# Masks and second copy of x loaded in eight pieces each, zeros multiplied in the tail, x let in three chunks ahead

## The diff under test

The masks come in eight pieces of two groups through two buffers, and each is loaded after chunk 6, 8, 16, 24, ... 56. `natural` comes in eight pieces, one behind each of the chunks 52 to 59. The load of `mid` moves from behind chunk 1 to behind chunk 2, and the constants that it feeds move one step on. AHEAD goes from 4 to 3. Rounds of four bf16 matmuls of zeros (`idle_round`, 512 columns) are put in the last couple, after the spreading of step 64, and ahead of `pool_last`.

```diff
-AHEAD = 4
+AHEAD = 3
...
-MASK_PIECES = ((0, 4), (4, 10), (10, GROUPS))
-MASK_AFTER = (6, 10, 14)
+MASK_GROUPS = 2
+MASK_PIECES = GROUPS // MASK_GROUPS
+MASK_BUF = 2
+MASK_AFTER = (6,) + tuple(MASK_GROUPS * BATCH * p for p in range(1, MASK_PIECES))
+SECOND_CONSTANTS_AT = 2
...
+NATURAL_PIECES = 4
+NATURAL_FROM = 52
...
             def load_masks(p):
-                first, end = MASK_PIECES[p]
-                sp.wait_ge(mask_zeroed, p + 1)
+                if p < MASK_BUF:
+                    sp.wait_ge(mask_zeroed, p + 1)
+                else:
+                    sp.wait_ge(unshifted, MASK_GROUPS * (p - MASK_BUF + 1))
+                first = MASK_GROUPS * p
...
+            def load_natural(half, piece):
+                first, rows = sum(LOADED[:half]), LOADED[half]
+                users = LAST_USERS // NATURAL_PIECES
+                at = half * LAST_USERS * D + piece * users * D
+                sp.wait_ge(pooled, NATURAL_AFTER)
+                sp.dma_start(natural_sb[0:rows, at:at + users * D],
+                             natural[first:first + rows, piece * users * D:(piece + 1) * users * D]).then_inc(in_natural, 16)
             for i in range(CHUNKS):
                 load_x(i)
-                if i == 1:
+                if NATURAL_FROM <= i < NATURAL_FROM + 2 * NATURAL_PIECES:
+                    load_natural(*divmod(i - NATURAL_FROM, NATURAL_PIECES))
+                if i == 2:
                     sp.dma_start(mid_sb[:, :], mid).then_inc(in_mid, 16)
...
-            pooled_by_then = NATURAL_AFTER
-            sp.wait_ge(pooled, pooled_by_then)
-            first = 0
-            for half in range(2):
-                rows = LOADED[half]
-                sp.dma_start(natural_sb[0:rows, half * LAST_USERS * D:(half + 1) * LAST_USERS * D],
-                             natural[first:first + rows, :]).then_inc(in_natural, 16)
-                first += rows
...
+            def idle_round(b):
+                for c in range(TILES):
+                    nc.tensor.matmul(bank[b][TILE * c:TILE * (c + 1), :], idle_w[:, :], idle_x[:, :], start=True, stop=True)
...
-                if i == 1:
+                if i == SECOND_CONSTANTS_AT:
                     constants_for_second()
...
                 if i == CHUNKS:
                     last_couple()
+                    idle_round(LAST_BANKS[0][0])
                     scores(LAST_GROUP)
...
+                if i == CHUNKS:
+                    for r in range(2):
+                        idle_round(7)
+            idle_round(7)
             pool_last()
```

More of the change, by code:

```diff
@@ L162, in penalties_at @@
     if step == 5:
-        return [0, 1]
+        return [0]
+    if step == 2 * BATCH:
+        return [1, 2]
     g, left = divmod(step, BATCH)
     return [g] if left == 0 and 2 <= g < GROUPS else []
-def mask_piece(g):
-    return max(p for p in range(len(MASK_PIECES)) if MASK_PIECES[p][0] <= g)
 def scores_at(step):
@@ L219, in pooling_program @@
         user_sel = sb("user_sel", [128, PART_ROWS, 128], bf16)
-        valid_i = sb("valid_i", [128, GROUPS, L], int32)
+        valid_i = sb("valid_i", [128, MASK_BUF, MASK_GROUPS, L], int32)
         penalty = sb("penalty", [128, GROUPS, L])
@@ L269, in pooling_program @@
         in_early, in_mid, in_later = sem("in_early"), sem("in_mid"), sem("in_later")
-        in_mask = [sem(f"in_mask{p}") for p in range(len(MASK_PIECES))]
+        in_mask = [sem(f"in_mask{p}") for p in range(MASK_PIECES)]
         x_in = [sem(f"x_in{k}") for k in range(XBUF)]
@@ L345, in load_masks @@
             def load_masks(p):
-                first, end = MASK_PIECES[p]
-                sp.wait_ge(mask_zeroed, p + 1)
-                for c in range(TILES):
-                    sp.dma_start(valid_i[TILE * c:TILE * c + USED_ROWS, first:end, :].rearrange("p g l -> p (g l)"),
-                                 masks[USED_ROWS * c:USED_ROWS * (c + 1), first * L:end * L]).then_inc(in_mask[p], 16)
+                if p < MASK_BUF:
[3 more added lines that the diff above has]
+                first = MASK_GROUPS * p
+                for c in range(TILES):
+                    sp.dma_start(valid_i[TILE * c:TILE * c + USED_ROWS, p % MASK_BUF, :, :].rearrange("p g l -> p (g l)"),
+                                 masks[USED_ROWS * c:USED_ROWS * (c + 1), first * L:(first + MASK_GROUPS) * L]).then_inc(in_mask[p], 16)
+            def load_natural(half, piece):
[5 more added lines that the diff above has]
+                             natural[first:first + rows, piece * users * D:(piece + 1) * users * D]).then_inc(in_natural, 16)
             for i in range(CHUNKS):
                 load_x(i)
-                if i == 1:
+                if NATURAL_FROM <= i < NATURAL_FROM + 2 * NATURAL_PIECES:
+                    load_natural(*divmod(i - NATURAL_FROM, NATURAL_PIECES))
+                if i == 2:
                     sp.dma_start(mid_sb[:, :], mid).then_inc(in_mid, 16)
@@ L528, in _ @@
                                         ALU.add, ALU.mult).then_inc(bias1_set, 1)
+            for b in range(MASK_BUF):
+                nc.vector.memset(valid_i[:, b, :, :], 0).then_inc(mask_zeroed, 1)
             dve.wait_ge(in_mid, 16)
@@ L550, in last_constants @@
                                             b1_cols[j], 0.5, ALU.add, ALU.mult).then_inc(far_set, 1)
-            for first, end in MASK_PIECES:
-                nc.vector.memset(valid_i[:, first:end, :], 0).then_inc(mask_zeroed, 1)
             def set_penalty(g):
-                dve.wait_ge(in_mask[mask_piece(g)], 16 * TILES)
-                nc.vector.tensor_scalar(penalty[:, g, :], valid_i[:, g, :], 0, PENALTY, ALU.is_equal, ALU.mult).then_inc(unshifted, 1)
+                p, at = divmod(g, MASK_GROUPS)
+                dve.wait_ge(in_mask[p], 16 * TILES)
+                nc.vector.tensor_scalar(penalty[:, g, :], valid_i[:, p % MASK_BUF, at, :], 0, PENALTY, ALU.is_equal, ALU.mult).then_inc(unshifted, 1)
                 dve.wait_ge(unshifted, g + 1)
@@ L624, in _ @@
             pe.wait_ge(idle_set, 2)
+            def idle_round(b):
+                for c in range(TILES):
+                    nc.tensor.matmul(bank[b][TILE * c:TILE * (c + 1), :], idle_w[:, :], idle_x[:, :], start=True, stop=True)
             for r in range(IDLE_ROUNDS):
-                for c in range(TILES):
-                    nc.tensor.matmul(bank[7][TILE * c:TILE * (c + 1), :], idle_w[:, :], idle_x[:, :], start=True, stop=True)
+                idle_round(7)
             pe.wait_ge(in_early, 16)
@@ L747, in pool_last @@
                                  start=True, stop=True).then_inc(turned_mm, 1)
-                pe.wait_ge(in_natural, 32)
+                pe.wait_ge(in_natural, 2 * NATURAL_PIECES * 16)
                 pe.wait_ge(turned, 1)
```

## What the kernel has to compute

```python
def ref(queries, x, masks, w1, b1, w2, b2, w3, b3):   # x: 2048 users, 200 positions, 128
    q = broadcast(queries[:, None, :], x.shape)
    feats = concatenate([q, x, q - x, q * x], axis=-1)      # 512 wide
    h = sigmoid(feats @ w1 + b1)                            # 80 units
    h = sigmoid(h @ w2 + b2)                                # 40 units
    scores = where(masks != 0, h @ w3 + b3, -2.0**32 + 1)
    return sum(softmax(scores, axis=1) * x, axis=1)         # 2048 x 128
```

## Where the time went without the edit

| | before |
|---|---|
| time, median of 2 runs | 157.11 us (155.87 to 158.35) |
| the profiled execution's own time | 156.41 us |
| span of the profiled execution, slowest core (core 5) | 154.6 us |
| spans of cores 0 to 7 | 152.7, 152.1, 151.6, 151.4, 151.3, 154.6, 152.2, 151.3 us |
| TensorE busy, core 5 | 142.8 us (92%) |
| TensorE busy from 26 to 134 us, core 5 | 107.88 of 108 us |
| VectorE, ScalarE, GpSimd busy | 121.8, 119.4, 121.2 us |
| DMA share and rate, 26 to 134 us | 0.72, 208 GB/s |
| DMA share and rate, 8 to 12 us | 1.00, 299 GB/s |
| granted TensorE clock, core 5 | 1.00 to 146 us, 0.90 from 146 to 148 us, 0.50 after |
| issue to landing of the two loads of `natural` | 7.8 and 11.5 us, issued at 129.8 and 130.3 us |

### Profiler output for the unedited kernel

One profiled execution on the slowest core, in us unless ns is written; L12 is line 12 of the kernel. 1 busy time (PEld: TensorE's weight loads), 2 busy tenths in 40 slices (PEclk: granted clock), 3 DMA queues, 4 the chain that ended last, 5 costly groups with the idle time before them and its releaser, 6 DMA issues.

```text
span 154.6 us, 7576 instructions; the slowest of 8 cores (151.3 to 154.6 us)
## 1 busy us (share of the span) xinstructions
PE 142.8 (92%) x2980; PEld 90.6 (59%) x2980; DVE 121.8 (79%) x618; ACT 119.4 (77%) x350; POOL 121.2 (78%) x162
## 2 busy tenths in 40 slices
PE   6679999999999999999999999999999999992780
PEld 2246687666666666666657666766666576652360
DVE  7847853797979798897979797979889797974550
ACT  3178988799888888888979799877888887980433
POOL 1999949899898989898989899898979898602130
PEclk9999999999999999999999999999999999999955
DMA  6899899887676867676666676676767777971000
GB/s 135 213 300 265 200 275 247 252 235 214 199 195 167 255 167 218 200 215 201 198 187 204 186 214 215 184 230 150 215 202 211 204 193 189 324 174 34 6 4 4
DMA packets 10508, 29.68 MB, mean 192 GB/s; under 512 B 1412, under 2 KB 1924, under 8 KB 10264
## 3 DMA queue, kind: packets, MB, share of 16 engines
q1 hardware_dynamic: 10472, 29.19, 67.2%
HBM read 29.06 MB, written 0.13 MB: 189 GB/s over the span
## 4 chain that ended last, share of the span: by engine, by line
PE 87%; DMA 5%; issue 2%; ACT 2%; SPq 1%; DVE 1%; ACTq 0%
PE bank L652 44%; PE bank L680 14%; PE bank L665 14%; PE bank L777 5%; DMA xs<-in_xT 5%; PE bank L714 4%; PE bank L718 4%; PE bank L754 2%; PE bank L693 1%; SPq L343 1%; ACT t L447 0%; ACT pooled_last L508 0%; ACT e L464 0%; PE bank L786 0%; ACT product L476 0%
## 5 line engine op out<-in xcount | busy, mean ns | idle before, releaser
L491 ACT ACTIVATE t<-bank,bias 128x200 f32<-128x200 f32 x256 | 88.6, 438 | 18.1 <-PE bank L652 17.5
L652 PE MATMUL bank<-xs,wx 128*32 128x200 f32 (+1 forms) x1536 | 78.7, 334 | 2.1 <-DMA xs<-in_xT 1.9
L600 DVE SCALAR_TENSOR_TENSOR xs<-xs,bank 128x200 f32<-128x200 f32 x236 | 68.9, 352 | 3.1 <-PE bank L777 3.0
L652 PEld LDWEIGHTS bank<-xs,wx 128*32 128x32 f32 (+1 forms) x1536 | 47.3, 105 | 29.7 <-issue 16.0
L413 POOL TENSOR_TENSOR wx<-wx_raw,w_xbc 128x320 f32<-128x320 f32 x63 | 55.5, 881 | 5.0
L403 POOL TENSOR_TENSOR wx_raw<-early_sb,later_sb 128x320 f32<-128x320 f32 x48 | 34.8, 725 | 0.0
L680 PE MATMUL bank<-t,w_rest 128*32 128x200 f32 x496 | 27.5, 332 | 0.0
L665 PE MATMUL bank<-t,mid_sb 128*32 128x400 f32 x248 | 26.8, 499 | 0.0
L447 ACT ACTIVATE t<-bank,bias 128x400 f32<-128x400 f32 x32 | 19.3, 604 | 9.6 <-PE bank L665 5.3
L385 POOL TENSOR_SCALAR part<-rest,later_sb 128x200 bf16<-128x200 f32 x15 | 11.7, 783 | 11.5 <-DVE rest L583 11.5
L680 PEld LDWEIGHTS bank<-t,w_rest 128*32 128x32 f32 x496 | 17.6, 110 | 4.3
(11 more groups left out here) (60 smaller groups left out, 87.4 us busy)
## 6 DMA issues: line engine op xcount, KB each, us to landing
xs<-in_xT SPq DMA_DIRECT2D x64, 400.0 KB, 4.3
xs<-in_natural SPq DMA_DIRECT2D x1, 1024.0 KB, 7.8
xs<-in_natural SPq DMA_DIRECT2D x1, 640.0 KB, 11.5
valid_i<-in_masks SPq DMA_DIRECT2D x8, 56.2 KB
later_sb<-in_later SPq DMA_DIRECT2D x1, 204.5 KB, 8.5
early_sb<-in_early SPq DMA_DIRECT2D x1, 194.0 KB, 2.8
valid_i<-in_masks SPq DMA_DIRECT2D x4, 37.5 KB
mid_sb<-in_mid SPq DMA_DIRECT2D x1, 112.5 KB, 6.9
```

The costliest lines, as they stand in the source:

```text
L491: last = nc.scalar.activation(t1[:, i % T1BUF, j, :], z1_of(i, n)[:, m * L:(m + 1) * L], ACT.Tanh, bias=bias1[:, j, i:i + 1], scale=0.5)
L600: nc.vector.scalar_tensor_tensor(x_of(u), x_of(u), 1.0, wide_of(q)[c][:, m * L:(m + 1) * L], ALU.mult, ALU.mult, accum_out=pooled_sb[:, u: ...
L652: last = nc.tensor.matmul(z1_of(i, n)[at:at + units, m * L:(m + 1) * L], wx[:, i % WBUF, j, h:h + units], x_of(i * CHUNK + j), start=True, ...
```

## A guess before measuring

TensorE, busy without a break from 26 to 134 us, was taken as the bound. Tail gain 4.0 us, less 0.4 for zeros and 0.8 for late x, gives 2.8 us off the profiled 156.4: 153.6 us, range 151.0 to 156.3.

## Measured

The edit cost 2.3% of the run time.

| | before | after |
|---|---|---|
| time, median of the runs | 155.94 us (155.33 to 160.12, 10 runs) | 160.62 us (158.64 to 162.92, 11 runs) |
| ratio to before | 1 | 1.023 (95% interval 1.018 to 1.028) |
| span of the profiled execution, slowest core | 154.6 us (core 5) | 158.8 us (core 6) |
| spans of cores 0 to 7 | see above | 156.8, 157.1, 157.4, 155.6, 158.5, 156.4, 158.8, 156.7 us |

A forecast was written before the change was run, and what follows sets the result against it.

The forecast's parts named there:

- What bounds the kernel: From 26 to 134 us TensorE is busy without a break; gains only at the two ends, losses wherever x comes late.
- The tail: Last couple and last pooling: stop and half clock go away, up to 4.3 us on core 5, 4.0 us on slowest core.
- The zeros: Four rounds of zero matmuls keep TensorE at work up to the last pooling, giving back some 0.4 us.
- The cause of that stop: Last couple: TensorE's instructions are fetched behind the landing second copy of x; 2.91 us on core 5, 1.53 on core 7.
- Taking the copy out of the tail: Second copy of x loaded in chunks 52 to 59 instead, freeing the last couple of its stop, 2.9 us on core 5.
- Three chunks ahead: Loads of x get 4.8 us to land, take median 4.1, up to 5.9 us; 0.8 us lost, copy included.
- The strongest way: Way to no gain: landings over 4.8 us stop TensorE 0.1 us in each of 61 chunks, 6 us, ending at 158.8.
- The DMA rate: Chunks 52 to 59: the copy raises traffic to near 290 GB/s, about the engines' limit; within the 0.8 us for x.
- The start: First chunks: x of chunk 2 comes earlier, that of chunk 3 later, counted as nothing.

## Looking back

### Why the prediction was wrong

The prediction was 153.6 us, 2.8 us faster. The kernel took 160.62 us where the kernel before took 155.94 us, 2.3% slower.

**What bounds the kernel: right.** TensorE has no pause from 26 to 134 us on the kernel before, so anything that makes x late there is paid in full. The prediction said so, and it is what happened.

**The tail: right in kind and size.** It had the stop in the last couple (2.91 us on core 5) and the half clock in the last pooling (3.39 us against 1.98 us) go away, 4.0 us less on the slowest core, less 0.4 us for the zeros. The tail after the last first-layer matmul shrank by 4.8 us on core 5 and by 2.4 us in the median of the cores, and has the same length, 12.5 to 12.6 us, on all of them. The zeros, put at 0.4 us, cost nothing that can be seen: 6.6 us from the last first-layer matmul to the last pooling, as on core 6 before, which had no stop (6.7 us). That the zeros are what keeps the clock is likely and not settled: with them the pooling took 1.98 us on every core, without them (and four chunks ahead) 3.62 us on one of the four cores that could be read, and the kernel before had it at 3.3 to 3.6 us on five of eight.

**The cause of that stop: the link to the copy is shown, and the traces speak for the mechanism.** The prediction took it for TensorE's instructions being fetched behind the copy. With four chunks ahead and the copy behind chunk 63 the stop was in the last couple, on four of eight cores, up to 3.1 us; with the copy in chunks 52 to 59 it was there, on five cores, up to 2.0 us, between matmuls with no wait between them. It follows the copy. And all 22 such stops in the traces end 1.3 to 1.6 us after a 16 KB packet of an instruction queue (q8) is done, while the one core of the kernel before without a stop had its packet 1.9 us ahead of need. The profile doesn't say which engine q8 serves, and no run moved its packets alone, so the fetch is well supported but not isolated. The Trainium skill ("Runtime: NRT & Kernel Launch", section "Instruction fetch mechanics") says that an engine's instructions are streamed in blocks by a DMA queue of its own, and that crossing a block is mostly hidden. The traces agree with the blocks and the queue; if these stops are block crossings, those behind the copy were not hidden here, at 0.2 to 3.1 us.

**Taking the copy out of the tail: a gain missed its price.** The prediction counted the 2.9 us as won and 0.8 us for x and the copy together. With four chunks ahead, where x is otherwise on time, the kernel falls from 7 to 30 first-layer matmuls behind the kernel before between 118 and 134 us, one chunk or 2.0 us, while the copy is loaded; and with the copy put behind the last load of x it took the same time, 155.93 us against 156.21 us. The gain was given back some chunks earlier.

**Three chunks ahead: the step that failed.** The prediction worked out the room, 4.8 us, and saw landings up to 5.9 us, and put 0.8 us on both this and the copy; "at the start ... I count as nothing". TensorE was 7.2 us late at the last chunk in the median: 1.4 us by 36 us, 2.6 us more by 118 us, the rest while the copy was loaded. With four chunks ahead and nothing else different it was 2.7 us late, so about 4.6 us are the price of three ahead and 2.7 us that of the copy and the rest of the change, where 0.8 us were counted for everything. This is the main cause of the result: **with x let in three chunks ahead, not four, TensorE stood for x 10.0 us on the slowest core where it had stood 1.9 us (medians of the cores: 7.4 and 2.0 us; 1.8 us on the changed kernel put back to four).** Put back to four, and nothing else, the changed kernel took 156.21 us where the kernel before took 158.12 us on the same chip (ratio 0.985) instead of 1.023; and the kernel before, with three and nothing else, had a ratio of 1.021 and was 5.9 us late at the last chunk. Its landings were as long as ever (median 4.0 us, longest 5.8 us). The sum should have taken each landing over the room as lost time that never comes back, since TensorE has no slack to catch up in, on the slowest of eight cores, and that for the start too, where chunk 3 can only be asked for when chunk 0 is done. "The strongest way" of the prediction, 0.1 us in each of 61 chunks, is near what came, in fewer and longer waits.

**The DMA rate was the wrong worry for most of the way.** The DMA share was 0.67 in a stretch where TensorE waited, near 1.0 only with the copy. The Trainium skill ("DMA: Bandwidth & Descriptors", section "Rules for kernel authors") has the rule to issue a DMA early and wait on it late, so that its fixed cost overlaps. The runs agree: with the same landings, one chunk (2.07 us) of earlier issue removed nearly all the waits.

**The start, counted as nothing.** The prediction had x of chunk 2 come earlier and x of chunk 3 later, and set one against the other. No gain shows: the first matmul of chunk 0 started at 4.7 to 6.7 us against 4.9 to 6.7 us, and by 36 us the mean of the cores was 1.4 us behind. On core 0 the first layer of chunk 4 started at 14.69 us against 13.85 us. Of that 0.21 us is a wait for x and 0.40 us one for `w_rest`, which is made from the later-loaded `mid`; with four chunks ahead this second wait is there on all eight cores (0.3 to 0.7 us), a small price of the change that the prediction didn't name.

### What to carry to other kernels

Compare the room of a prefetch (from the event that lets a load in to the first use of its data) with the longest landings on all cores, not with the median; where the engine that uses the data has no pause, each landing over the room is lost for good. A low DMA share doesn't say that loads are on time. A big load moved out of the tail takes its disturbance with it, so count its price where it lands before you count the gain.

### What was unexpected of the hardware

With a large transfer in flight TensorE stopped between two matmuls that have no wait between them, for up to 3.1 us, on seven of the eight cores of the kernel before, on five with four chunks ahead, and on four with the copy behind the last chunk. Where it stopped went with where the transfer was put, and when it went on followed the end of a 16 KB packet of an instruction queue by 1.3 to 1.6 us, each of 22 times. Where TensorE was late for want of x the stop was rare: on the changed kernel no such stop is in the records of the stretch of the copy or of the tail, and on the kernel before with three chunks ahead, which loads the copy where it did before, it is left on two cores of eight (1.0 and 1.5 us). And the longest waits for x on three cores of the changed kernel (2.5, 2.2 and 2.1 us) were followed by a granted clock of 0.69, 0.70 and 0.66 over a window of 4 us, so a late load can cost twice: on the first of them 72 matmuls ran in a window that was busy throughout, where one at the full clock holds 92. Not always: core 7 of the same kernel waited 2.54 us once and kept its full clock.
